# Language-model tower on eight cores: the experts' shares multiply the first layer's result, and TensorE sums the experts

## What was changed

The first layer takes its tokens as fp32r high and low pieces, stacked on 128 partitions, against w1 copied twice on the partitions and itself split in a high and a low part: two fp32r matmuls. The bias of the first layer goes to GELU's bias operand. The router contracts over the same 128 rows, in float32. The shares come from the two largest logits by `0.5 * (1 + tanh(score - half of their sum))`, are split in a high and a low piece, turned on TensorE, copied by ScalarE, spread over the partitions of their experts by a matmul with a 0/1 matrix, and multiplied on VectorE into GELU's result. The second layer then contracts over two experts at a time and accumulates all four pairs, and the bias, in 64 columns of PSUM. VectorE adds that to `h`. w2 and b2 lose their preparation in earlier stages on GpSimd, and w1 gets one in the window attention.

```diff
...
@@ -150,11 +150,15 @@
                 "wp": sb("w_wp", [D + 1, D]),
                 "hmask": sb("w_hmask", [P, H]),
                 "vmask": sb("w_vmask", [P, 2]),
-                "router": sb("e_router", [D, EXPERTS]),
-                "w1": sb("e_w1", [D + 1, EXPERTS * D]),
-                "w2": sb("e_w2", [P, EXPERTS // 2, 2, D]),
-                "b2rows": sb("e_b2rows", [D + 1, EXPERTS * D], BF16),
-                "one": sb("e_one", [D + 1, P], BF16),
+                "router": sb("e_router", [P, EXPERTS]),
+                "w1": sb("e_w1", [P, EXPERTS * D]),
+                "w1high": sb("e_w1high", [P, EXPERTS * D], F32R),
+                "w1low": sb("e_w1low", [P, EXPERTS * D], F32R),
+                "b1": sb("e_b1", [P, EXPERTS // 2]),
+                "w2": sb("e_w2", [P, EXPERTS // 2, D]),
+                "b2": sb("e_b2", [2 * EXPERTS, D]),
+                "pick": sb("e_pick", [2 * EXPERTS, EXPERTS // 2, P]),
+                "pickr": sb("e_pickr", [2 * EXPERTS, EXPERTS // 2, P], F32R),
                 "loaded": ctx.enter_context(nc.semaphore("tail_loaded")),
             },
         }
...
@@ -717,10 +710,6 @@
         @block.gpsimd
         def _(pool):
             ch = Chain(pool, weights)
-            tail = k["tail"]
-            pool.wait_ge(tail["loaded"], TAIL_LOADS * 16)
-            ch.add(nc.gpsimd.tensor_tensor(tail["w2"][:], bcast(ssm["w2in"][:].unsqueeze(2), [P, EXPERTS // 2, 2, D]),
-                                           bcast(tail["vmask"][:].unsqueeze(1).unsqueeze(3), [P, EXPERTS // 2, 2, D]), ALU.mult))
             for g in range(B):
                 pool.wait_ge(u_used, 4 * (g + 1) + 2)
                 nc.gpsimd.tensor_tensor(turned[:, 1, :], part[:, 1, 0, :], part[:, 1, 1, :], ALU.add).then_inc(sums, 1)
@@ -734,6 +723,7 @@
             for low, raw, high in ((mem["keylow"][0:D], ssm["keyw"][:], mem["keyhigh"][0:D]),
                                    (mem["wqlow"][0:D], ssm["wq"][:], mem["wqhigh"][0:D]), (low, raw, high)):
                 ch.add(nc.gpsimd.tensor_tensor(low, raw, high.bitcast(F32), ALU.subtract))
+            pool.wait_ge(k["tail"]["loaded"], TAIL_LOADS * 16)
 
         @block.vector
         def _(e):
...
@@ -1774,12 +1756,10 @@
             pool.wait_ge(ones, B + 1)
             for g in range(2):
                 key_blocks(g, g)
-            pool.wait_ge(b2_in, 16)
-            G.memset(k["tail"]["one"][:], 1.0).then_inc(ones, 1)
-            pool.wait_ge(ones, B + 2)
-            G.memset(k["tail"]["b2rows"][:], 0.0).then_inc(ones, 1)
-            pool.wait_ge(ones, B + 3)
-            split_biases(nc, k["tail"]["b2rows"], b2, b2left, b2low, Chain(pool, biased))
+            tail, ch = k["tail"], Chain(pool, prepared)
+            ch.add(G.tensor_copy(tail["pickr"][:], tail["pick"][:]))
+            ch.link(G.tensor_copy(tail["w1high"][:], tail["w1"][:]))
+            ch.add(G.tensor_tensor(tail["w1low"][:], tail["w1"][:], tail["w1high"][:].bitcast(F32), ALU.subtract))
 
         @block.vector
         def _(e):
@@ -1850,8 +1830,11 @@
 
 
     bank, h, ident = k["bank"], k["h"], k["ident"]
-    XT, LG, HID, OUT = bank[0:2], bank[2], bank[3:5], bank[5:7]
+    XT, LG, HID, OUT = bank[0:2], bank[2], bank[3:5], bank[5]
+    LAST = (bank[6], bank[3], bank[4], bank[7])
+    COMBT, COMB = (bank[7], bank[2]), bank[0:2]
     E, PAIRS = EXPERTS, EXPERTS // 2
+    NEVER, TAKEN = 3.4e38, -3e38
     with ExitStack() as c:
         def sb(name, shape, dt=F32):
             return c.enter_context(nc.sbuf_tensor(f"e_{name}", shape, dt))
...
@@ -1903,66 +1884,121 @@
 
             def route(g):
 
-                pe.wait_ge(xs_ready, g + 1)
+                pe.wait_ge(xs_low, g + 1)
                 for x in range(TT):
-                    last = T.matmul(LG[:, (g * TT + x) * E:(g * TT + x + 1) * E], xs[0:D, g, x * P:(x + 1) * P], router[:],
+                    last = T.matmul(LG[:, (g * TT + x) * E:(g * TT + x + 1) * E], xs[:, g, x * P:(x + 1) * P].bitcast(F32), router[:],
                                     start=True, stop=True)
                 last.then_inc(routed, 1)
 
             def hidden(i):
 
                 g, p = i // PAIRS, i % PAIRS
-                if i == 0:
-                    pe.wait_ge(ones, 1)
                 if i >= 2:
                     pe.wait_ge(gelued, i - 1)
-                T.matmul(HID[i % 2][:], w1[:, p * P:(p + 1) * P], xs[:, g, :], start=True, stop=True).then_inc(hid_ready, 1)
-
-            def output(x):
-
-                g = x // TT
-                if x % TT == 0:
-                    pe.wait_ge(gelued, PAIRS * (g + 1))
-                if x >= 2:
-                    pe.wait_ge(out_used, x - 1)
+                T.matmul(HID[i % 2][:], w1high[:, p * P:(p + 1) * P], xs[:, g, :], start=True, stop=False)
+                T.matmul(HID[i % 2][:], w1low[:, p * P:(p + 1) * P], xs[:, g, :], start=False, stop=True).then_inc(hid_ready, 1)
+
+            def turn_shares(g):
+
+                pe.wait_ge(combined, g + 1)
+                for x in range(TT):
+                    last = T.transpose(COMBT[g][0:2 * E, x * P:(x + 1) * P], comb[:, g * TT + x].rearrange("p a e -> p (a e)"), ident[:])
+                last.then_inc(comb_turned, 1)
+
+            def spread_shares(i):
+
+                g, p = i // PAIRS, i % PAIRS
+                if p == 0:
+                    pe.wait_ge(rows_ready, g + 1)
+                if i >= 2:
+                    pe.wait_ge(scaled_ready, i - 1)
+                else:
+                    pe.wait_ge(xs_low, B)
+                T.matmul(COMB[i % 2][:], pick[:, p, :], rows_t[:, g, :], start=True, stop=True).then_inc(spread, 1)
+
+            def bias(to, g, x):
+
+                T.matmul(to, rows_t[:, g, x * P:(x + 1) * P].bitcast(F32), b2[:], start=True, stop=False)
+
+            def weigh(to, g, x, p):
+
+                return T.matmul(to, scaled[:, g, p, x * P:(x + 1) * P], w2[:, p, :], start=False, stop=(p == PAIRS - 1))
+
+            def outputs_first():
+
+                pe.wait_ge(scaled_ready, PAIRS)
+                for x in range(TT):
+                    to = OUT[:, x * D:(x + 1) * D]
+                    bias(to, 0, x)
+                    for p in range(PAIRS):
+                        last = weigh(to, 0, x, p)
+                last.then_inc(out_ready, 1)
+
+            def outputs_last():
+
+                pe.wait_ge(gelued, B * PAIRS)
+                pe.wait_ge(rows_ready, B)
+                for x in range(TT):
+                    bias(LAST[x][:, 0:D], 1, x)
                 for p in range(PAIRS):
-                    s = slice(p * P, (p + 1) * P)
-                    T.matmul(OUT[x % 2][:, s], one[:], b2rows[:, s], start=True, stop=False)
-                    last = T.matmul(OUT[x % 2][:, s], hid[:, g, p, x % TT * P:(x % TT + 1) * P],
-                                    w2[:, p].rearrange("p a d -> p (a d)"), start=False, stop=True)
-                last.then_inc(out_ready, 1)
+                    pe.wait_ge(scaled_ready, PAIRS + p + 1)
+                    for x in range(TT):
+                        last = weigh(LAST[x][:, 0:D], 1, x, p)
+                        if p == PAIRS - 1:
+                            last.then_inc(out_ready, 1)
 
             for g in range(B):
                 turn_in(g)
-            warm_up(nc, k, 4)
+            warm_up(nc, k, 8)
             for g in range(B):
                 route(g)
-            warm_up(nc, k, 4)
             for i in range(PAIRS):
                 hidden(i)
-            for x in range(NT):
-                if x + TT < NT:
-                    hidden(x + PAIRS)
-                output(x)
+            turn_shares(0)
+            hidden(PAIRS)
+            for p in range(PAIRS):
+                spread_shares(p)
+            turn_shares(1)
+            for i in range(PAIRS + 1, B * PAIRS):
+                hidden(i)
+            for p in range(2):
+                spread_shares(PAIRS + p)
+            outputs_first()
+            for p in range(2, PAIRS):
+                spread_shares(PAIRS + p)
+            outputs_last()
 
         @block.scalar
         def _(act):
             A = nc.scalar
+
+            def gelu(i):
+
+                act.wait_ge(hid_ready, i + 1)
+                A.activation(hid[:, i // PAIRS, i % PAIRS, :], HID[i % 2][:], ACT.Gelu, bias=b1[:, i % PAIRS:i % PAIRS + 1]).then_inc(gelued, 1)
+
+            def copy_rows(g):
+
+                act.wait_ge(comb_turned, g + 1)
+                A.activation(rows_t[:, g, :], COMBT[g][0:2 * E, :], ACT.Copy).then_inc(rows_ready, 1)
+
             for g in range(B):
                 act.wait_ge(turned, g + 1)
-                A.activation(xs[0:D, g, :], XT[g][0:D, :], ACT.Copy).then_inc(xs_ready, 1)
-            act.wait_ge(lowered, 1)
-            A.activation(ex[:], low[:], ACT.Exp).then_inc(exped, 1)
-            for i in range(B * PAIRS):
-                act.wait_ge(hid_ready, i + 1)
```

(140 more changed lines are left out.)

## What the kernel has to compute

```python
def _moe(tokens, router_w, w1, b1, w2, b2):          # 8 experts, 64 -> 64 -> 64, TOP_K = 2
    logits = tokens @ router_w.T
    probs = softmax(logits, axis=-1)
    rw, re = top_k(probs, TOP_K)
    rw = rw / maximum(rw.sum(-1, keepdims=True), 1e-12)
    combine = zeros((N, E)).at[arange(N)[:, None], re].set(rw)
    out = tokens
    for e in range(E):
        h = gelu(tokens @ w1[e] + b1[e], approximate=False)
        y = h @ w2[e] + b2[e]
        out = out + combine[:, e:e + 1] * y
    return out
h = h + _moe(layernorm(h), ...)
```

## The kernel as it stood

| | |
|---|---|
| median of the timed runs | 827.34 us (826.74 to 828.29) |
| profiled execution | 828.54 us |
| its span on the slowest core | 826.7 us (other cores 820.1 to 824.7) |
| PE busy | 770.2 us (93%) |
| DVE busy | 711.6 us (86%) |
| ACT busy | 658.0 us (80%) |
| POOL busy | 606.9 us (73%) |
| first instruction of the experts | 796.55 us |
| last VectorE instruction starts | 823.88 us, and takes 0.43 us |

### Its profile

How to read it: one execution, slowest core, us unless ns; L and a number is a source line. 1 busy time by engine, 2 the same in 40 slices (tenths; PEclk the granted TensorE clock), 3 DMA queues, 4 the chain that set the end, 5 groups by cost and what they waited for, 6 DMA issues and landing times. The chain is left out here.

```text
span 826.7 us, 14323 instructions; the slowest of 8 cores (820.1 to 826.7 us)
## 1 busy us (share of the span) xinstructions
PE 770.2 (93%) x4136; PEld 532.3 (64%) x4136; DVE 711.6 (86%) x2026; ACT 658.0 (80%) x1332; POOL 606.9 (73%) x698
## 2 busy tenths in 40 slices
PE   7497799999999999999999999999999999998886
PEld 6345555667676767676766676767676767676565
DVE  7957688999999999999998999999999997755546
ACT  7232489899988999998988999989899999975541
POOL 0735398979898889888888888888888888873410
PEclk6658899999999999999999999999999999999989
DMA  8200000002001100200020002000200000000000
GB/s 224 89 1 2 0 1 1 0 24 80 2 1 55 49 0 2 99 6 1 2 103 1 2 1 102 1 1 2 103 1 1 1 1 1 2 1 1 1 1 13
DMA packets 4519, 20.21 MB, mean 24 GB/s; under 512 B 2207, under 2 KB 2790, under 8 KB 3386
## 3 DMA queue, kind: packets, MB, share of 16 engines
q1 hardware_dynamic: 4442, 19.30, 6.9%
HBM read 19.04 MB, written 0.26 MB: 23 GB/s over the span
## 5 line engine op out<-in xcount | busy, mean ns | idle before, releaser
L962 POOL TENSOR_TENSOR k_wlow<-k_w,k_whigh 128x512 fp32r<-128x512 f32 x384 | 494.7, 1311 | 87.0 <-ACT k_whigh L1235 86.6
L1424 DVE SCALAR_TENSOR_TENSOR k_w<-bank,k_ew 128x512 f32<-128x512 f32 x512 | 345.0, 679 | 23.1 <-PE bank L1044 13.9
L1231 ACT ACTIVATE k_ew<-bank 128x512 f32<-128x512 f32 x512 | 298.3, 596 | 9.9 <-PE bank L1015 7.2
L1235 ACT ACTIVATE k_whigh<-k_w 128x512 fp32r<-128x512 f32 x384 | 242.5, 631 | 43.7 <-DVE k_w L1424 41.0
L1036 PE MATMUL bank<-k_whigh,k_thigh 128*128 128x512 f32 x384 | 216.0, 563 | 3.9 <-ACT k_kvs L1247 3.6
L1015 PE MATMUL bank<-k_pieces,k_sel 128*128 128x512 f16 x512 | 197.7, 387 | 10.2 <-DVE k_w L1424 9.1
L1044 PE MATMUL bank<-k_wlow,k_thigh 128*128 128x512 f32 x384 | 155.0, 404 | 0.2 <-POOL k_wlow L962 0.2
L1041 PE MATMUL bank<-k_whigh,k_tlow 128*128 128x512 f32 x384 | 154.2, 402 | 0.0
L1039 PE MATMUL bank<-k_w,k_table 128*128 128x512 f32 x256 | 133.3, 602 | 0.0
L1015 PEld LDWEIGHTS bank<-k_pieces,k_sel 128*128 128x128 f16 x512 | 53.9, 106 | 94.7 <-issue 46.6
L1036 PEld LDWEIGHTS bank<-k_whigh,k_thigh 128*128 128x128 f32 x384 | 75.0, 195 | 26.5 <-issue 16.6
(11 more groups left out here) (300 smaller groups left out, 1129.8 us busy)
## 6 DMA issues: line engine op xcount, KB each, us to landing
k_table<-in_table SPq DMA_DIRECT2D x8, 2048.0 KB, 8.8
k_sel<-in_pair_sel SPq DMA_DIRECT2D x1, 512.0 KB
wtab<-in_w_tables SPq DMA_DIRECT2D x1, 288.0 KB, 2.8
bxcx<-in_ssm_bc SPq DMA_DIRECT2D x1, 256.0 KB, 2.8
wk<-in_wq_pk_keys SPq DMA_DIRECT2D x1, 256.0 KB, 5.4
out<-h SPq DMA_DIRECT2D x2, 128.0 KB, 2.0
e_w<-in_w SPq DMA_DIRECT2D x1, 130.0 KB
wq<-in_wq SPq DMA_DIRECT2D x1, 128.0 KB
```

The source lines that it names most:

```text
L962: G.tensor_tensor(wlow[:, r, :], wt[:, r, :], whigh[:, r, :].bitcast(F32), ALU.subtract).then_inc(s["wlow"], 1)
L1231: A.activation(ew[:, g % 4, :], Z[g % 4][:], ACT.Exp).then_inc(s["exp"], 1)
L1235: A.activation(whigh[:, g % RING, :], wt[:, g % RING, :], ACT.Copy).then_inc(s["whigh"], 1)
L1424: V.scalar_tensor_tensor(wt[:, g % RING, :], Z[g % 4][:], -SHIFT, ew[:, g % 4, :], ALU.is_ge, ALU.mult).then_inc(s["weight"], 1)
```

## Forecast, written ahead of the run

The last stage was taken as bound by TensorE's chain of waits, then VectorE's token tiles. Its last addition at 822.1 against 824.3 us gave 827.34 - 2.2 = 825.1, plus 0.3 for stalls: 825.4 us, range 822.8 to 828.6.

## Timing with the edit

New time over old: 1.0092, so slower.

The changed kernel takes 835.59 us (median of 4 runs, 834.35 to 836.27) against 827.82 us: a ratio of 1.0092, 95% interval 1.0076 to 1.0109. It is slower by about 7.8 us.

The account below looks back on a forecast made before the run.

Parts of the forecast that it names:

- the price of the output records: Last stage, TensorE: 80 short output records at 0.12 us each, taken from the router's 16 records, cost 2 x 4.8 us.
- The sum: Last stage, step by step: router done 801.2, first outputs 811.8 to 816.5, last outputs to 821.9, last addition 822.1 us.
- The rival: Last stage: TensorE's waits between 802 and 811 us drop the clock to 0.50; about 829.5 us; slower by over 0.2% 0.12.
- Halving the first layer: Last stage, TensorE: two fp32r matmuls replace two fp32 records of 605 ns; fp32r records of that width take 402 ns.
- The chain up to the outputs: Last stage: router 801.2, shares 804.7, first rows copied 806.1, spread-and-scale 809.5, GELU 812.1, first outputs from 811.8 us.
- the four spread-and-scale rounds: Last stage, after first rows copied at 806.1 us: four rounds to 809.5 us, the second copy holding ScalarE until then.
- its last output matmul: Kernel before, last stage: TensorE bounds up to this matmul at about 814 us, then VectorE's token tiles until 824.3 us.
- the 2.2 that was forecast: Last stage: the last addition at 822.1 us comes 2.2 us before the old 824.3 us.
- off the path: GpSimd, early in the kernel: the weight of w2's mask is off the path; no gain was counted for it.

## Review

### Why the prediction was wrong

The forecast was 825.4 us with a range of 822.8 to 828.6; the kernel takes 835.59 us, 7.8 us more than before. The experts stage was forecast at 25.5 us on the slowest core and took 37.0: 17.0 instead of 15.2 up to the first output, and 20.0 instead of 10.3 from there to the last addition.

- **The main cause: TensorE's clock fell to 0.50 (1.2 GHz) in the last stage and stayed there.** On all eight cores every output record ran at 0.50; in the kernel before they ran at 1.00. With filler matmuls in TensorE's waits and output records widened from 64 to 128 columns, the clock stayed at 1.00 almost throughout and the kernel took 826.05 us for more work, 9.5 us less. The stage then took 27.9 to 29.7 us instead of 36.6 to 37.8, against 27.7 to 28.1 before.
- **The step that failed was the price of the output records.** The sum gave 80 short records 0.12 us each, the pitch (from start to start) that the router's records had at 1.00, and no term for a fallen clock. Ten such records, one token tile, took 1.40 us at 1.00 and 2.51 us at 0.50. From the first output record to the last addition the changed kernel takes 831.36 - 811.38 = 20.0 us; with the clock held it is 11.5 us on a core whose stage takes 27.9. The 8.5 us between them are most of the 9.1 us by which that stage is shorter than the changed kernel's.
- **The rival was named, and its size and its condition were wrong.** A fall of the clock was given 829.5 us, with the waits as the only source. By the sum's own terms, records that take twice as long add 9.6 us, which makes 835.0 and not 829.5: the price given was less than half of what its words say, and the words were near to the 835.59 measured. Fillers in the waits alone gave 831.69 us: the clock was 1.00 up to the outputs, then fell to 0.50 within 3 to 5 us of gapless 64-column records. Wider records alone gave 835.16 us, since the clock was already down. Only both together held it, on five of eight cores throughout. So there are two causes, and with either one left the kernel keeps more than half of the 9.5 us: 5.6 with the 64-column records left, 9.1 with the waits left.
- **Halving the first layer was worth less than nothing here.** The forecast counted it as removed work. With the first layer back in float32 the kernel took 830.57 us, 5.0 us faster, and the first output came no later (after 16.2 to 16.7 us on the five cores that kept the clock up to it): ScalarE's GELU and VectorE's scaling set the pace, and the work saved turned into waits that lowered the clock.
- **The chain up to the outputs was right in its first steps.** Counted from the stage's start, the router was forecast to end at 4.6 us and ended at 4.5, the shares at 8.1 and at 8.1, the four spread-and-scale rounds at 12.9 and at 13.1. The first output was forecast at 15.2 us; it came at 17.0 on the slowest core, and at 16.3 on most cores with the clock held, so 1.1 us of it was the sum's own error. What the prediction said of the kernel before was off too: its last output matmul starts at 819.69 us and not at about 814, where VectorE begins to set the pace. Tanh stands between two GELUs and cost no table load: the stage has one, 1.28 us at 796.05, ahead of both.
- **Even at full clock there was little to gain.** Ahead of the first output the new stage takes 16.3 us and the old one 9.4; the outputs take 11.5 and 18.4. A 64-column tile takes 1.40 us against 1.50 for a 128-column one, so with 64 columns and the clock held the stage would be about 27.9 - 8 x 0.10 = 27.1 us (an estimate from these runs), 0.6 us under the old one and not the 2.2 that was forecast. The kernel with the clock held is 1.55 us faster than the one before, but not by this stage, which is no shorter.
- **GpSimd's masking of w2, which the change removes, was called off the path, and that is not quite so.** In the kernel before, beside it, VectorE's first sum of the state-space layer took 1.01 us instead of 0.23, and on four of eight cores the clock was then at 0.50 for the input projection (14.0 us against 7.1). Without it there both are gone, in the changed kernel too. With the masking moved later the kernel took 826.58 us (ratio 0.9990, 0.9979 to 1.0001), with it gone 826.79 us (0.9989, 0.9977 to 1.0001). It may pay back part of the stage's 9.3 us, so that the whole loss is 7.8; how much is not settled.

The Trainium skill, "TensorE: Matmul & The Clock Gate", Part 1, says of the clock that "the default state is throttled, and activity releases the throttle". The trace agrees for the fall after waits (the granted clock was 0.70 on average from 800 to 810 us, with TensorE busy 8.12 of 10 us). It differs where activity is read as busy time: at 10.00 busy of 10 us the clock stayed at 0.50. The measurement decides. The Trainium skill, "SBUF — State Buffer", section "SBUF: two separate sides", describes the port pair that VectorE and GpSimd share as an exclusive lock held for a whole instruction; the sum that ended with GpSimd's masking (1.01 us, and 0.23 without it) agrees.

### What to carry to other kernels

Before work is taken from TensorE in a stretch where other engines set the pace, ask what clock is left for the dense part behind it, and price that part at both clocks (here 1.40 and 2.51 us a tile). A busy share of 1.00 does not say that the clock is full: read the granted clock beside it, above all where rows of matmuls each load 128 columns of weights to move 64, as the outputs do here. Moving work from VectorE's tail ahead of the outputs only shifts it when the next product waits for it: at the full clock the outputs became 6.9 us shorter here, and what stands ahead of them 6.9 us longer.

### What was unexpected in the hardware

- While 64-column float32 records ran back to back the clock fell from 1.00 within 3 to 5 us (with the waits filled), and where it was at 0.50 ahead of them it stayed there for the 20 us that they lasted.
- Records of 128 columns held a clock of 1.00 (on two of eight cores with a dip of some 3 us), but brought one of 0.50 back only 16 to 20 us after the first output. In the kernel before, eight float32 records of 64 columns and 16 warm-up records of 128 columns had needed about 5 us (TensorE without a gap from 790.97 us at 0.50, the clock at 1.00 from 796).
- At 0.50 a fp32r record of 512 columns had a pitch of 0.43 us against 0.23 at 1.00, so the clock doubles the first layer too.
